# Five tiles in parts and six shifted by VectorE in the second half of the first stage, and the selections moved to the start

### Which function is being tuned?

```python
v = x.reshape(B, C, N)                      # 4, 256, 25600
key_sm = softmax(v, axis=1)                 # over channels
q_sm = softmax(v, axis=2)                   # over positions
vq = einsum('bcn,bdn->bcd', v, q_sm)        # first stage of the kernel
out = einsum('bcn,bcd->bnd', key_sm, vq)
y = einsum('bchw,oc->bohw', gamma * out + x, conv_w) + conv_b
fused = relu(bn1(conv1x1(haar_dwt(y), fusion_w)))
spatial = sigmoid(conv7x7([mean_c(fused), max_c(fused)])) * fused
channel = sigmoid(mlp(mean(spatial)) + mlp(max(spatial))) * spatial
result = haar_idwt(relu(bn2(conv1x1(channel, proj_w)))) + y
```

### What does the change do?

Passes 10 to 19 have five tiles in parts (before: four), and VectorE shifts six tiles in them (before: four), GpSimd the other four. The buffers for the parts grow to five tiles. VectorE makes the selections between the second and the last of the maxima steps of the first load, and does norm_rest ahead of maxima(1); before, both stood behind help_shift(1). A tile of 128x128 f32 that nothing uses moves what is allocated after it.

```diff
-SPLIT_TILES = 4
-SPLIT_TILES_OF = {0: 0, 2: 2, 3: 2}
+SPLIT_TILES = 5
+WIDE_FROM = 10
+SPLIT_TILES_OF = {**{s: 4 for s in range(WIDE_FROM)}, 0: 0, 2: 2, 3: 2}
@@
-HELP = {s: 5 if s in (3, 4, 6, 7) else 4 for s in range(S)}
+HELP = {s: 6 if s >= WIDE_FROM else 5 if s in (3, 4, 6, 7) else 4 for s in range(S)}
@@
         fused_split = sb("fused_split", [P, CT, PXS], F32R)
+        sb("beside_split", [P, P])
@@
-            run_maxima(0)
+            run_maxima(0, 1, RUN - 2)
+            selections()
+            run_maxima(0, RUN - 2)
             fold_run(0)
             norm_scales()
             maxima(0)
@@
             run_maxima(1)
             fold_run(1)
+            norm_rest()
             maxima(1)
             run_maxima(2, 1, 3)
             help_shift(1)
-            selections()
-            norm_rest()
             run_maxima(2, 3)
             fold_run(2)
```

### What does the profiler show before the change?

The page is one execution under the profiler, slowest core; times in us unless marked ns, Lnnn a source line. Parts: engine busy times, 40 slices in busy tenths (PEclk is TensorE's granted clock), DMA queues, the critical chain, the costliest instruction groups (busy, mean ns, idle before and its releaser), DMA issues.

```text
span 671.6 us, 11840 instructions; the slowest of 8 cores (669.8 to 671.6 us)
## 1 busy us (share of the span) xinstructions
PE 642.6 (96%) x4421; PEld 616.1 (92%) x4421; DVE 530.0 (79%) x930; ACT 410.1 (61%) x604; POOL 397.6 (59%) x171
## 2 busy tenths in 40 slices
PE   1799999999999999999999999999999999999995
PEld 0588989899899999999999999999999999989995
DVE  5789998999987766675666767877687888879997
ACT  4456667566675675664665555674566734686663
POOL 1377899989986646262635555353635551018875
PEclk9989999999999999999999999999999999999999
DMA  8944443564462476656564636657575242398974
GB/s 236 278 129 128 145 145 132 170 200 150 150 195 80 157 236 184 209 158 235 157 230 130 195 110 173 226 159 236 158 231 185 78 165 90 91 336 283 325 297 197
DMA packets 69847, 123.73 MB, mean 184 GB/s; under 512 B 3664, under 2 KB 60384, under 8 KB 66336
## 3 DMA queue, kind: packets, MB, share of 16 engines
q1 hardware_dynamic: 67952, 120.77, 55.2%
q10 hardware_dynamic: 1840, 2.22, 1.6%
HBM read 96.70 MB, written 26.28 MB: 183 GB/s over the span
## 4 chain that ended last, share of the span: by engine, by line
PE 92%; DVE 3%; issue 1%; DMA 1%; ACT 1%; SPq 0%; DVEq 0%; ACTq 0%
PE psum L1683 62%; PE psum L1601 17%; PE psum L1606 8%; PE psum L1634 2%; DMA early_rows<-in_x_rows 1%; PE psum L1554 1%; PE psum L1763 1%; PE psum L1582 1%; PE psum L1573 1%; PE psum L1787 1%; DVE block_parts L910 0%; DVE select L725 0%; DVE psum L753 0%; DVE key_maxT L722 0%; DVE out L887 0%
## 5 line engine op out<-in xcount | busy, mean ns | idle before, releaser
L1163 POOL TENSOR_TENSOR key_lo<-load_ring,key_hi 128x1024 fp32r<-128x1024 f32 (+1 forms) x57 | 108.3, 1916 | 150.7 <-ACT key_hi L1306 150.7
L1683 PE MATMUL psum<-vq_hi,key_hi 128*128 128x258 f32 x380 | 108.1, 284 | 0.4 <-DVE out L887 0.4
L1683 PE MATMUL psum<-vq_lo,key_hi 128*128 128x258 f32 x380 | 106.7, 281 | 0.0
L1683 PE MATMUL psum<-vq_hi,key_lo 128*128 128x258 f32 x380 | 106.6, 280 | 0.0
L822 DVE TENSOR_TENSOR load_ring<-load_ring,psum 128x1024 f32<-128x1024 f32 (+1 forms) x60 | 62.2, 1039 | 41.9 <-PE psum L1634 41.6
L1683 PE MATMUL psum<-o_hi,g_hi 128*128 128x320 f32 x304 | 94.5, 311 | 0.0
L1683 PE MATMUL psum<-o_lo,g_hi 128*128 128x320 f32 x304 | 94.3, 310 | 0.0
L1683 PE MATMUL psum<-o_hi,g_lo 128*128 128x320 f32 x304 | 94.2, 310 | 0.0
L887 DVE SCALAR_TENSOR_TENSOR out<-psum,attn_inv,out 128x256 f32<-128x256 f32 x200 | 87.6, 480 | 3.7 <-DVE attn_inv L883 0.2
L1169 POOL TENSOR_TENSOR o_lo<-out,o_hi 128x1280 fp32r<-128x1280 f32 x19 | 67.8, 3568 | 24.7 <-ACT o_hi L1317 24.7
L1306 ACT ACTIVATE key_hi<-load_ring 128x1024 fp32r<-128x1024 f32 (+1 forms) x57 | 51.6, 916 | 49.0 <-PE psum L1683 49.0
(11 more groups left out here) (248 smaller groups left out, 1811.9 us busy)
## 6 DMA issues: line engine op xcount, KB each, us to landing
out<-in_x_pos SPq DMA_DIRECT2D x20, 1280.0 KB, 7.7
load_ring<-in_x_keys SPq DMA_DIRECT2D x20, 1280.0 KB, 7.9
y_scratch<-y_out SPq DMA_DIRECT2D x20, 640.0 KB, 5.6
out<-result SPq DMA_DIRECT2D x19, 640.0 KB, 6.6
load_ring<-in_x_rows SPq DMA_DIRECT2D x8, 1280.0 KB, 7.9
late_rows<-in_x_rows SPq DMA_DIRECT2D x4, 1280.0 KB, 8.1
last_rows<-in_x_rows SPq DMA_DIRECT2D x4, 1280.0 KB, 8.4
more_y<-y_scratch SPq DMA_DIRECT2D x4, 1280.0 KB, 10.0
```

What stands on the lines that cost most here:

```text
L1163: pool.tensor_tensor(piece_of(by_place(key_lo_of(s)), n), piece_of(slot4(s % 2), n), piece_of(by_place(key_hi_of(s)), n).bitcast(F32), ALU ...
L1683: last = pe.matmul(dst, a, x, start=(i == 0 and a is a_hi and x is x_hi), stop=(i == len(pairs_) - 1 and a is a_lo))
```

### How fast was the old version?

| what | before |
|---|---|
| time, median of 2 runs | 674.22 us (674.2 to 674.23) |
| profiled execution, own time | 673.8 us |
| its span, slowest core | 671.6 us |
| PE busy | 642.6 us, 96% |
| DVE busy | 530.0 us, 79% |
| ACT busy | 410.1 us, 61% |
| POOL busy | 397.6 us, 59% |

### Faster or slower?

The kernel needs nearly the same time, 0.3% less.

| what | before | after |
|---|---|---|
| time, median | 674.26 us | 672.25 us |
| ratio, 95% interval | | 0.997 (0.9962 to 0.9978) |
| profiled execution, own time | 673.8 us | 672.25 us |
| its span, slowest core | 671.6 us | 670.0 us |
| PE busy | 642.6 us | 640.4 us |

The changed kernel is 2.0 us (0.3%) faster.

The account below looks back on a forecast made before the run. TensorE was taken as the first stage's bound, VectorE as the second half's after the change. +5 us less 3.3 to 4, less some 0.5, gave about +0.8 us: 675.0 us, range 671.5 to 678.5.

Parts of the forecast that it names:

- The selections cost 4.3 us wherever they stand, so moving them delays the first products by 3.8 us.: First load: selections put ahead of its last maximum delay the first products by 3.8 us, to 19.7 us.
- The gap of TensorE and the slow clock behind it go, which brings 4 us.: Start: run_max is ready before TensorE asks; the third pass starts near 40 us, not 44: -4 us.
- GpSimd, full near 100 us, may hand on only 3.3 of the gain.: After the start: GpSimd, full near 100 us, may pass on only 3.3 of the 4 us gained.
- VectorE becomes the bound of the second half with 9.05 us per pass, and that costs about 5 us, less 0.5.: Second half: VectorE needs 9.05 us against TensorE's 8.37, about +5 us, less some 0.5 us of VectorE's remaining waits.
- TensorE saves 0.15 us per pass by the fifth tile in parts.: Second half: TensorE saves 0.15 us in each of ten passes, falling to 8.37 us per pass.
- The other side: Whole kernel: VectorE has more waits to give up, enlarged shifts cost 3 us, 4 us gain stands: 672.5 us; no separate chance.

Follow-up runs that it names:

- the start alone: The kernel before with only the selections and norm_rest moved to their new places: 667.67 us, ratio 0.9901.
- the wide passes alone: The changed kernel with the selections and norm_rest back at their old places: 679.03 us, ratio 1.0068 against the kernel before.

### Why was the prediction wrong?

The forecast was a slightly slower kernel, +0.8 us; it is 2.0 us faster. The measured time lies inside the range, the direction is the wrong one. The cause of the outcome: the selections and norm_rest, moved to where GpSimd is idle, bring 6.9 us (667.67 against 674.57 with this move alone), and the wider passes of the second half take back 4.5 (679.03 with them alone). The forecast had the second sum right and the first at 3.3 to 4 us.

- **The selections cost 4.3 us wherever they stand, so moving them delays the first products by 3.8 us.** This step failed. They were priced at the durations of their old place, where each waited for GpSimd. In the first load's wait, with GpSimd idle, the two long ones take 0.42 and 0.21 us, all four 0.9 us, and the first products start at 15.75 us instead of 15.90. Made at both places in one kernel, the same select instruction took 0.21 us and then 2.24 us, ending just behind GpSimd's operation, and the kernel took 678.06 us. The sign was in the trace of before: VectorE's two selections ended at 26.19 and 28.46 us, just behind GpSimd's shift and low parts of the rows on the same core, at 25.91 and 28.40. The page GPSIMD Engine Reference of the Trainium skill, in Key points, says that GpSimd shares its SBUF interfaces with VectorE's instructions that have two SBUF inputs or run in a 2-port mode; by that rule the trace agrees for select, which has two inputs from SBUF and waited 2.0 us. The instruction on key_maxT has one input from SBUF. It takes 0.42 us for 512 elements per partition, where a step of the row maxima, with an input in PSUM, takes 0.70 us for as many, so it works at a higher rate; that this is the 2-port mode is likely, but no run shows it.
- **The gap of TensorE and the slow clock behind it go, which brings 4 us.** Right that both go, too small in size. The third pass was forecast near 40 us and starts at 36.59 (before 43.88): 4.3 us from the stop and 3.0 from the clock (1.00 over 30 to 40 us, before 0.66); on other cores the clock gave back as little as 1.4 us. The forecast charged the delay of 3.8 us against it, and that delay did not come: this is the term that turned the sign of the sum. With the start alone the kernel took 667.67 us, -6.9.
- **GpSimd, full near 100 us, may hand on only 3.3 of the gain.** It handed on nearly all. With the start alone the last pass of the stage started at 188.23 us instead of 194.67 on the slowest cores: 6.4 us of the 7.3 arrived, a loss of 0.9 us beside the 0.7 that the forecast allowed. By the medians of the eight cores nothing was lost (6.7 us early at the third pass, 6.8 at the last). GpSimd did not hold the gain back; the gain itself was too small in the forecast.
- **VectorE becomes the bound of the second half with 9.05 us per pass, and that costs about 5 us, less 0.5.** Right. The shift of six tiles takes 1.74 us (before, of four, 1.21), the passes 9.04 us, and the wide passes alone cost 4.5 us (679.03 against 674.57). With six tiles shifted and only four in parts the kernel took 672.67 us, as the whole change, so the shift is enough to do it.
- **TensorE saves 0.15 us per pass by the fifth tile in parts.** It was worth nothing measurable, as another engine is the bound: taking the fifth tile out again left the time at 672.67 us. With four tiles shifted and five in parts, GpSimd's loop took 8.99 us per pass, above the 8.52 us that TensorE had needed before, and the kernel 670.84 us, 3.4 us behind the kernel with the start alone. The forecast did not foresee that GpSimd would be a bound here.
- **The other side named 672.5 us: the longer shifts cost only 3 us, and 4 us of early gain stand.** The measured 672.25 us lies beside it by luck. The wider passes cost 4.5 us and not 3, and the start brought 6.9 and not 4.

### What carries over to other kernels?

An instruction that is much longer than its size tells (here 50 elements per partition in 2.24 us, against 0.21 us elsewhere) may be waiting, and then its cost belongs to its place. The views of waits don't list such time, as it stands in the instruction's own duration: look at what GpSimd does when it ends, before moving it at its old price. A change in two halves can be a gain and a loss that hide each other; here the start alone is 4.6 us faster than the whole (667.67 against 672.25). Where three engines each need about as long for a pass (here about 8.5 us), giving work from the first to the second moved the bound and didn't lower it.

### What was not expected of the hardware?

- VectorE's two long selections stretch from 0.42 and 0.21 us to 2.08 and 2.24 us when they are issued while GpSimd works on SBUF, and the GpSimd operation beside the second one stretches too, from 2.38 to 2.52 us. VectorE's steps of the row maxima, which have one input in PSUM, ran at the same length beside GpSimd as without it (0.69 us at 24.57 us in the changed kernel, 0.69 us at 9.66 us). Its key maxima, which read SBUF alone, took 2.81 us in pass after pass beside GpSimd.
- A stop of 4.78 us cost TensorE more than itself: 3.0 us more until the third pass. Behind it the granted clock was 0.50 (1.2 GHz) from 31 to 37 us, and four products took 1.92 us that take 1.03 at full clock (2.4 GHz). This is the slowest core. On the eight cores of the kernel before the stop is 4.78 to 4.80 us, and the work from there to the third pass takes 11.06 to 12.59 us, where all cores of the changed kernel take 9.6: the same stop cost 1.4 us more on one core and 3.0 on another.
- On a chip that granted 0.81 of the clock from 40 to 180 us, the kernel with five tiles in parts and four shifted was 9.1 us faster than the kernel before (689.35 against 698.47), at full clock 3.2 us (670.84 against 674.07). The slower clock makes TensorE the bound again.
